# Layer 0 attention: each engine's work on a pair of heads in a written order of its own

### What does this kernel compute?

```python
q = (rmsnorm(x @ q_a_w) @ q_b_w)              # 32 heads x (128 plain + 64 rotary)
kv = rmsnorm(ckv[..., :64]) @ kv_b_w          # 32 heads x (128 key + 128 value)
scores = (q_nope . k_nope + q_pe . k_pe) * 192 ** -0.5
scores = where(topk_mask & causal, scores, -inf)
attn = softmax(scores)
out = (attn @ v) @ o_w
```

### What was edited?

The common `run`/`step` frame and the constants of distance (`AHEAD`, `AT`, `W_STEP`, `LATE`) go. Each engine gets a list of calls that is repeated once per pair ("turn"), in an order written out for it; a number above 15 is a unit of the next pair (`unit_of`), and pieces are counted in the same way (`piece_of`). Turns run from -2 to IT+1, and a call for a unit that isn't there does nothing. What is computed, the shapes, the buffers and the number of instructions on the data are as before. Two waits are now stated (`maximum` for `exp_done`, DVE's `keep` for `weighed`). The load of the raw query weights is issued behind the store of the first half of a pair's context, for pair i+3, instead of ahead of the pair's stores for pair i+2.

```diff
-        def step(i, u, left):              # PE
-            if there(u + 7, left):
-                scores(i, u + 7)
-            if there(u + 3, left):
-                turn(i, u + 3)
-            q["pe"](pe, i, u, left)        # pieces at u = 2, 4, 7, 10
-            for s in AT.get(u, ()):        # {14: 0-3, 17: 4-7, 20: 8-11}
-                weigh(i, s)
...
+        turns = range(-2, IT + 2)
+        def unit_of(i, v):
+            n = i * NU + v
+            return divmod(n, NU) if 0 <= n < IT * NU else None
...
+        for i in turns:                    # PE
+            turn(i, 4)
+            query(i, 5)
+            scores(i, 9)
+            scores(i, 10)
+            turn(i, 5)
+            turn(i, 6)
+            scores(i, 11)
+            scores(i, 12)
+            weigh(i - 1, 2)
+            turn(i, 7)
+            scores(i, 13)
+            turn(i, 8)
+            scores(i, 14)
+            turn(i, 9)
+            scores(i, 15)
+            turn(i, 10)
+            query(i, 6)
+            scores(i, 16)
+            turn(i, 11)
+            scores(i, 17)
+            turn(i, 12)
+            query(i, 7)
+            turn(i, 13)
+            scores(i, 18)
+            turn(i, 14)
+            turn(i, 15)
+            scores(i, 19)
+            scores(i, 20)
+            scores(i, 21)
+            weigh(i, 0)
+            turn(i, 16)
+            query(i, 8)
+            turn(i, 17)
+            scores(i, 22)
+            scores(i, 23)
+            turn(i, 18)
+            turn(i, 19)
+            weigh(i, 1)
+            scores(i, 24)
```

```diff
     def maximum(i, v):                     # DVE
         dve.wait_ge(scored, START + i * NU + v + 1)
+        if v >= 2 or i > 0:
+            dve.wait_ge(exp_done, START + i * NU + v - 1)
...
-        def step(i, u, left):              # DVE
-            if there(u + 5, left):
-                inverse(i, u + 5)
-            q["dve"](dve, i, u, left)
-            if there(u + 2, left):
-                keep(i, u + 2)
-            if there(u + 7, left):
-                maximum(i, u + 7)
+        for i in turns:                    # DVE
+            maximum(i, 6); inverse(i, 5); keep(i, 2); maximum(i, 7); inverse(i, 6)
+            maximum(i, 8); keep(i, 3); keep(i, 4); maximum(i, 9); inverse(i, 7)
+            maximum(i, 10); query(i, 5); inverse(i, 8); inverse(i, 9); keep(i, 5)
+            inverse(i, 10); keep(i, 6); maximum(i, 11); maximum(i, 12); keep(i, 7)
+            keep(i, 8); inverse(i, 11); maximum(i, 13); inverse(i, 12); maximum(i, 14)
...
-            pool.step: normalise(i, u + 5), then the pieces' parts of that step
+        for i in turns:                    # POOL
+            normalise(i, -2); add(i, 2); normalise(i, -1); normalise(i, 0); low(i, 2)
+            weights(i + 1)
+            normalise(i, 1); normalise(i, 2); add(i, 3); normalise(i, 3); add(i, 4)
+            normalise(i, 4); low(i, 3); normalise(i, 5) ... normalise(i, 10); low(i, 4)
+            add(i, 5); normalise(i, 11); low(i, 5); normalise(i, 12); normalise(i, 13)
...
                 for half in range(2):      # SP
                     sp.wait_ge(ctx_done, START + 2 * i + half + 1)
                     sp.dma_start(ctx_d[i][...], ctxst[half])
+                    if half == 0 and i + 3 < IT:
+                        q["sp"](sp, i + 3)
```

More of the change, by code:

```diff
@@ L1305, in latent_attention @@
     NU = 2 * ST
-    AHEAD = 7
     NT = 3
@@ L1344, in chunks_of, with piece_of @@
             return [(3 * (r // 2) + 2, 0, t + 1)]
[L1346 to L1355, removed]
+        turns = range(-2, IT + 2)
+        def unit_of(i, v):
+            n = i * NU + v
+            return divmod(n, NU) if 0 <= n < IT * NU else None
+        def piece_of(i, k, first):
+            n = i * q["pieces"] + k
+            return divmod(n, q["pieces"]) if first <= n < IT * q["pieces"] else None
         def place(i, v):
@@ L1371, in scores @@
                 def scores(i, v):
-                    a, t, kind, w = unit(v % NU)
+                    if not unit_of(i, v):
+                        return
+                    i, v = unit_of(i, v)
+                    a, t, kind, w = unit(v)
                     q["ready"](pe, i, v)
@@ L1383, in turn @@
                 def turn(i, v):
-                    _, t, kind, w = unit(v % NU)
+                    if not unit_of(i, v):
+                        return
+                    i, v = unit_of(i, v)
+                    _, t, kind, w = unit(v)
                     pe.wait_ge(norm_done, START + i * NU + v + 1)
@@ L1394, in turn, with weigh, weigh_step @@
                         ins.then_inc(turned, 1)
-                def weigh(i, s):
+                def weigh(i, block_):
+                    if 0 <= i < IT:
+                        for s in range(4 * block_, 4 * block_ + 4):
+                            weigh_step(i, s)
+                def weigh_step(i, s):
                     half, j = STEPS[s]
@@ L1409, in weigh, with query @@
                     ins.then_inc(weighed, 1)
-                def step(i, u, left):
-                    if there(u + 7, left):
-                        scores(i, u + 7)
-                    if there(u + 3, left):
-                        turn(i, u + 3)
-                    q["pe"](pe, i, u, left)
-                    for s in AT.get(u, ()):
-                        weigh(i, s)
-                    if i > 0:
-                        for s in AT.get(u + NU, ()):
-                            weigh(i - 1, s)
-                q["pe_first"](pe)
[L1424 to L1427, removed]
+                def query(i, k):
+                    if piece_of(i, k, q["pieces"]):
+                        q["pe"](pe, *piece_of(i, k, q["pieces"]))
+                q["pe_first"](pe)
+                for i in turns:
[38 more added lines that the diff above has]
+                    scores(i, 24)
             @block.vector
@@ L1445, in keep @@
                 def keep(i, v):
+                    if not unit_of(i, v):
+                        return
+                    i, v = unit_of(i, v)
                     buf, g, at = place(i, v)
+                    if v % ST == 0 and i * 2 + v // ST >= NBUF:
+                        dve.wait_ge(weighed, START + ((i * 2 + v // ST - NBUF) // 2 + 1) * NSTEP)
                     for n, j0, m in chunks_of(v):
@@ L1451, in keep, with query @@
                                             bank4(ps, bank_t[n % NT])[:, 0:m]).then_inc(pt_done[n % NT], 1)
-                def step(i, u, left):
-                    if there(u + 5, left):
-                        inverse(i, u + 5)
-                    q["dve"](dve, i, u, left)
-                    if there(u + 2, left):
-                        keep(i, u + 2)
-                    if there(u + 7, left):
-                        maximum(i, u + 7)
-                q["dve_first"](dve)
-                run(step)
+                def query(i, k):
+                    if piece_of(i, k, 2):
+                        q["dve"](dve, *piece_of(i, k, 2))
@@ new lines, in _ @@
+                q["dve_first"](dve)
+                for i in turns:
+                    maximum(i, 6)
+                    inverse(i, 5)
+                    keep(i, 2)
+                    maximum(i, 7)
+                    inverse(i, 6)
+                    maximum(i, 8)
+                    keep(i, 3)
+                    keep(i, 4)
+                    maximum(i, 9)
+                    inverse(i, 7)
+                    maximum(i, 10)
+                    query(i, 5)
+                    inverse(i, 8)
+                    inverse(i, 9)
+                    keep(i, 5)
+                    inverse(i, 10)
+                    keep(i, 6)
+                    maximum(i, 11)
+                    maximum(i, 12)
+                    keep(i, 7)
+                    keep(i, 8)
+                    inverse(i, 11)
+                    maximum(i, 13)
+                    inverse(i, 12)
+                    maximum(i, 14)
+                    keep(i, 9)
+                    keep(i, 10)
+                    maximum(i, 15)
+                    inverse(i, 13)
+                    if i >= 0:
+                        query(i, 6)
+                    keep(i, 11)
+                    inverse(i, 14)
+                    inverse(i, 15)
+                    maximum(i, 16)
+                    keep(i, 12)
+                    maximum(i, 17)
+                    if i < 0:
+                        query(i, 6)
+                    keep(i, 13)
+                    maximum(i, 18)
+                    inverse(i, 16)
+                    inverse(i, 17)
+                    keep(i, 14)
+                    maximum(i, 19)
+                    keep(i, 15)
+                    query(i, 7)
+                    maximum(i, 20)
+                    maximum(i, 21)
+                    inverse(i, 18)
+                    inverse(i, 19)
+                    keep(i, 16)
+                    inverse(i, 20)
+                    keep(i, 17)
+                    query(i, 8)
```

(98 more changed lines are left out.)

9 lines of the change are left out of this document (4 added, 5 removed).

### What does the profiler show before the change?

How to read it: one execution, slowest core, us unless ns; L and a number is a source line. 1 busy time by engine, 2 the same in 40 slices (tenths; PEclk the granted TensorE clock), 3 DMA queues, 4 the chain that set the end, 5 groups by cost and what they waited for, 6 DMA issues and landing times. The chain is left out here.

```text
span 1725.6 us, 27244 instructions
## 1 busy us (share of the span) xinstructions
PE 1626.4 (94%) x8810; PEld 1219.4 (71%) x8810; DVE 1080.4 (63%) x2489; ACT 847.3 (49%) x1592; POOL 714.2 (41%) x741
## 2 busy tenths in 40 slices
PE   6899998999988999999999999899989999999998
PEld 5688887888767667767667767587745555568887
DVE  3656568999738677777677777345766776410222
ACT  3465565443326555555555555443245565653321
POOL 1212223444647566666566665376101111222221
PEclk9999999999999999999999999999989999999999
DMA  8522333220200000000000000373522422231111
GB/s 249 183 90 62 97 90 82 62 66 23 78 15 7 20 19 32 19 19 26 19 19 32 19 19 19 112 234 101 167 48 54 88 64 58 52 102 55 49 49 49
DMA packets 113020, 114.16 MB, mean 66 GB/s; under 512 B 39776, under 2 KB 72000, under 8 KB 112896
## 3 DMA queue, kind: packets, MB, share of 16 engines
q1 hardware_dynamic: 110592, 108.40, 22.3%
q10 hardware_dynamic: 2304, 4.20, 0.7%
HBM read 83.97 MB, written 28.44 MB: 65 GB/s over the span
## 5 line engine op out<-in xcount | busy, mean ns | idle before, releaser
L1474 ACT ACTIVATE a_p<-a_sm,a_nmax 128x640 f32<-128x640 f32 (+7 forms) x256 | 198.6, 777 | 141.0 <-DVE a_nmax L1435 139.4
L1517 POOL TENSOR_SCALAR a_p<-a_p,a_rinv 128x640 f32<-128x640 f32 (+7 forms) x256 | 190.6, 748 | 164.3 <-DVE a_rinv L1443 163.2
L1435 DVE CUSTOM_DVE_ANT_0 a_sm<-ps,maskb 128x640 f32<-128x640 f32 (+7 forms) x256 | 192.1, 751 | 97.0 <-PE ps L1379 95.1
L2371 DVE CUSTOM_DVE_ANT_0 ga_sm<-ps,strip 128x640 f32<-128x640 f32 (+1 forms) x224 | 163.2, 755 | 72.5 <-PE ps L2278 71.0
L2392 ACT ACTIVATE ga_pt<-ps 128x1024 f32<-128x1024 f32 (+1 forms) x192 | 147.8, 810 | 113.6 <-PE ps L2301 112.6
L1391 PE MATMUL ps<-ident,a_p 128*128 128x128 f32 x1152 | 172.5, 275 | 17.0 <-DVE a_pt L1450 16.8
L1391 PEld LDWEIGHTS ps<-ident,a_p 128*128 128x128 f32 x1152 | 135.4, 140 | 42.6 <-issue 16.9
L2432 POOL TENSOR_SCALAR_AFFINE_SELECT ga_pt<-ga_pt 128x512 f32<-128x512 f32 x64 | 40.6, 635 | 266.1 <-ACT ga_pt L2392 266.0
L1379 PE MATMUL ps<-kh,lq_qh 128*128 128x512 f32 (+4 forms) x384 | 128.6, 389 | 16.5 <-DVE a_nmax L1435 11.0
L952 DVE SCALAR_TENSOR_TENSOR idx<-ix_r,ix_sgc,idx 128x256 f32<-128x256 f32 (+6 forms) x105 | 90.8, 885 | 73.9 <-ACT ix_r L918 73.9
L1406 PE MATMUL ps<-a_pt,vst 128*64 128x512 f32 (+3 forms) x768 | 134.2, 492 | 1.8 <-DVE a_pt L1450 1.1
(11 more groups left out here) (315 smaller groups left out, 3976.6 us busy)
## 6 DMA issues: line engine op xcount, KB each, us to landing
idx<-ctx_d SPq DMA_DIRECT2D x32, 256.0 KB, 3.3
idx<-wvo_d SPq DMA_DIRECT2D x32, 256.0 KB, 4.0
ga_qst<-qkd SPq DMA_DIRECT2D x42, 128.0 KB, 4.3
f_wr<-in_L_ffn_w SPq DMA_DIRECT2D x18, 256.0 KB, 2.7
x<-in_L_attn_hidden_states SPq DMA_DIRECT2D x16, 256.0 KB, 4.4
op_wo<-in_L_attn_o_w SPq DMA_DIRECT2D x8, 512.0 KB, 4.9
ix_w<-in_L_attn_idx_wq_w SPq DMA_DIRECT2D x64, 64.0 KB, 1.9
ix_fo<-in_L_attn_o_w SPq DMA_DIRECT2D x8, 512.0 KB, 4.7
```

Source lines behind the costliest of these rows:

```text
L1435: dve.tensor_tensor_reduce(out=in_row(sm[kind][:, 0:w], w), in0=in_banks(slots[kind], w), in1=in_row(maskb[:, MASK_OFF[t]:MASK_OFF[t + 1]] ...
L1474: act.activation(p[kind][:, v // 2 % 2, 0:w], sm[kind][:, 0:w], ACT.Exp, bias=nmax[:, v % 4:v % 4 + 1], scale=-1.0, accum_out=rsum[:, v % ...
L1517: pool.tensor_scalar(mine, mine, rinv[:, v % 4:v % 4 + 1], 1.0, ALU.mult, ALU.mult).then_inc(norm_done, 1)
L2371: dve.tensor_tensor_reduce(out=in_row(sm[kind][:, 0:w], w), in0=in_banks(slots[kind], w), in1=in_row(strip[:, S - w:], w), scale=-1.0, sca ...
```

### How fast was the old version?

| | us |
|---|---|
| median of 3 runs | 1732.19 |
| lowest, highest | 1729.11, 1736.12 |
| the profiled execution's own time | 1727.31 |
| its span in the profile | 1725.6 |
| PE busy over the span | 1626.4 (94%) |
| DVE, ACT, POOL busy over the span | 1080.4, 847.3, 714.2 |
| layer 0 attention, first scores to last scores | 510.0 to 1092.2 |

### What did the forecast say?

PE was taken to bound the stage, busy 35.42 of 37.00 us a pair. About two thirds of its 1.58 us idle would go, 1 us a pair, 16 us in all: 1732 - 16 = 1716 us, range 1703 to 1736.

### Faster or slower?

Change in run time: -2.2%.

| | before | after |
|---|---|---|
| median | 1732.19 us (5 runs, 1727.35 to 1736.12) | 1690.14 us (5 runs, 1686.73 to 1694.68) |
| ratio to before, 95% interval | | 0.9776 [0.9755, 0.9797] |
| span of the profiled execution (its time 1686.73) | 1725.6 | 1685.0 |
| PE busy over the span | 1626.4 (94%) | 1610.0 (96%) |
| DVE, ACT, POOL busy | 1080.4, 847.3, 714.2 | 1083.1, 851.7, 714.2 |

The kernel became 2.2% faster, 42 us of the medians. Of the 40.6 us by which the spans differ, 39.0 lie in layer 0 attention: fourteen pairs at 2.85 us less (39.9 us), a longer last pair (28.4 instead of 25.3 us between ACT's last two copies of a first half of context, +3.1) and a start that is 2.2 us shorter. The stages before it, which the change doesn't touch, took 2.2 us less in this execution, those behind it 0.5 us more.

What follows compares the result with a forecast made beforehand.

Steps and rivals of the forecast that it cites:

- What bounds the stage: Layer 0 attention: PE bounds it, busy 35.42 of 37.00 us a pair; DVE has 27.4, POOL 23.1, ACT 20.8.
- Which waits would go: On PE: transposes waiting for DVE to empty a PSUM bank, 0.97 us a pair; scores waiting for DVE's maximum, 0.5.
- the size of what can be won: PE in each pair: only idle time can go, 37.00 - 35.42 = 1.58 us, some 25 us in all.
- Two thirds: Share of PE's idle time expected to go: 1 us a pair, 16 us over the stage.
- Start and end: Filling and emptying the pipeline should cost about what they cost now; the prologue's operations still follow one another.
- The way to the other side: PE's query piece behind unit 16's transposes waits for POOL, 2.5 us a pair: 1747 us; slower by over 0.5%: 0.15.

### Why the kernel became faster, and why the prediction was too small

**Main cause.** In layer 0 attention PE has no noted wait left in the steady part, and one lateness of 0.1 us a pair within its busy time. A pair of heads takes 34.17 us instead of 37.02, and PE is busy for all of it. The order alone does this: with the old order written out in the new lists, all else of the change kept, the kernel took 1728.33 us and a pair 37.01 us. In the old order PE started late at six places of each pair, each time just behind a copy or a maximum of DVE, and lost 2.7 us there, which is nearly all of the 2.85 us.

**What bounds the stage: right.** The prediction said that PE bounds it and that DVE, ACT and POOL, at 27.4, 20.8 and 23.1 us a pair, only matter by when they deliver. Their work is unchanged after.

**Which waits would go: right.** It named transposes that wait for a PSUM bank (0.97 us a pair) and scores that wait for a maximum (0.5 us). Both are zero after. Its reason, that DVE's query pieces move away from the copies and maxima, does not hold by itself: in the old kernel that move alone gave 1780.82 us.

**The step that failed: the size of what can be won.** The prediction took PE's busy time, 35.42 us a pair, for the floor, and so put lateness inside that time at nothing, so that at most 37.00 - 35.42 = 1.58 us a pair (25 us) could go, and then took two thirds of it, 1 us. Measured were 2.85 us a pair: all of the 1.58 us of idle time, and 1.27 us that the profile had booked as busy. Most of the busy part is lateness too. The modelled end of a matmul lies behind the start of the next one when they follow each other without delay (three transposes are shown with 0.49 us, and the next work starts 0.25 us after them), so a wait of 0.1 to 0.4 us disappears wholly or in great part under it. In the kernel before, scores start 0.63 us after three transposes that need 0.25, just when the maximum they need is done; 0.12 us of that are idle, and no wait is noted. Over the six late places of a pair 1.1 us were booked as busy; the rest of the 1.27, some 0.2 us, is the smaller number of changes on PE (0.1) and what was not located. With one swap on DVE in the new order, which made one maximum late, a pair got 0.32 us longer at exactly one place, 0.24 of it booked as busy.

**Not the cause: fewer changes between scores and transposes on PE.** The new list has 11 runs of scores a pair, the old one 16. A list with 16 runs and no idle time took 34.28 us a pair, so at most 0.11 of the 2.85 us belong to that. A list with 8 runs was longer (34.47), by new lateness within the busy time.

**Two thirds was a guess that the order would be imperfect.** It isn't: no idle time is left. Nothing in the rows spoke for a third remaining. 16 pairs at 1.58 us would have given 25 us; the prediction's range ended at 1703 us, 13 us above what came, and even the full idle time would only have given 1707.

**Start and end: nearly as said.** The prediction expected the filling and emptying of the pipeline to cost what it did. The start took 2.2 us less, the last pair 3.1 us more. Why the last pair grew stays open: from the last scores to the next stage both kernels take 20 us, with 3.6 us of noted waits in each, so it isn't the emptying behind the last scores.

**The way to the other side: a real one, with a small lead.** The prediction feared that PE would ask for a query piece before POOL had split its weights, 2.5 us a pair. In the new order the split ends 0.4 us before its use. What the prediction left out is a block of weighing that takes PE 2.3 us right ahead of unit 16's transposes; POOL's two operations run under it. With ACT's and POOL's lists put back to the old order the wait came, and larger: PE stood 5.7 us a pair at that piece and the kernel took 1828.43 us, a part of it by a lower granted clock (0.92 from 600 to 1000 us).

**What the lists are worth one by one.** The four lists are one schedule. Beside the run with old lists on ACT and POOL, DVE alone back in equal steps gave 1799.31 us, and PE alternating in strict turn 1777.39 us (at a granted clock of 0.95), both slower than the kernel before. The same holds from the old side: moving only DVE's query operations behind its copy and maximum gave 1780.82 us, and doing PE's steps in twos 1850.41 us. What did help there were small moves at places where the trace shows something late: two swaps gave 36.53 us a pair, eight moves 36.1 us and 1712.85 us. So equal steps could be repaired one place at a time, but only a third of the way with eight moves: the largest late place, 0.76 us, was still there, and small new ones had come. How many more it takes was not tried.

**What can still be had.** All lists rearranged once more gave 34.08 us a pair and 1681.58 us, most of it at the start of the stage (4.4 us of the 7.3 by which it got shorter). Its interval overlaps that of the kernel after, and the two were not timed beside each other. In the steady part 0.09 us a pair were left by order.

### What carries over to other kernels?

Before the idle time of a bounding TensorE is taken as the most that an order can win, look for lateness inside its busy time: compare the distance from start to start of the same group of matmuls at several places, and where one is longer, see whether the operation it depends on ended just then. Change the order of in-order engines together, from measured durations, and ask of each list where its consumer stands in the others; one swap of two neighbours cost 0.3 us a pair here and two gave 0.5, and one or two whole lists put back to the old order cost 7 to 10 us a pair. If a pattern repeats to a hundredth of a microsecond, every such place counts as often as the pattern runs.

### What did the runs show of the hardware?

In the kernel after, the profile counts TensorE as busy for all of 480 us (555 to 1035) at a granted clock of 1.00, while it takes in results of DVE, ACT and POOL all along. Where it waited more than before, its clock could fall as well: the mean from 600 to 1000 us was 0.92 with ACT's and POOL's old lists, 0.95 with PE's strict alternation and 0.96 with PE's steps in twos, where PE was busy 334, 364 and 336 of 400 us. With DVE in equal steps and 351 of 400 us busy it stayed at 1.00, with DVE's query pieces moved and 359 busy it was 0.99. In the run with ACT's and POOL's old lists PE stood still for 5.75 us up to 777.87; the query piece behind that wait ran at 0.50 (the 1.2 GHz level) and took 2.50 us, where the same piece takes 1.40 at 1.00. What tells the runs that lose clock from those that don't was not tried.

A lateness of a few tenths of a microsecond between matmuls shows in the distance of their starts and not, or not wholly, in the idle time: 0.10 us were lost with no idle time, 0.32 with 0.08 us, 0.38 with 0.12 us. A change between transposes and score matmuls cost PE about 0.02 us (0.11 us a pair for five more runs of scores).
